# Four 16-bit products of constants in each round of two small networks, in a graph kernel on one core

**Profile.** How to read it: one execution, slowest core, us unless ns; L and a number is a source line. 1 busy time by engine, 2 the same in 40 slices (tenths; PEclk the granted TensorE clock), 3 DMA queues, 4 the chain that set the end, 5 groups by cost and what they waited for, 6 DMA issues and landing times. The chain is left out here.

```text
span 8214.2 us, 73646 instructions
## 1 busy us (share of the span) xinstructions
PE 2704.7 (33%) x11024; PEld 1969.5 (24%) x11024; DVE 4020.3 (49%) x11951; ACT 1100.9 (13%) x2510; POOL 6050.4 (74%) x5912
## 2 busy tenths in 40 slices
PE   5653200000000000000000111489766665666698
PEld 1110000000000000000000011377655555555576
DVE  7866533333333333333333565477433333334588
ACT  0000000000000000000000000245323222222344
POOL 5777777777777777777777777774777777776676
PEclk9855555555555555555555555555555566565555
DMA  3323222222222222222222222343222222222343
GB/s 98 114 73 65 60 48 51 52 54 53 48 53 48 53 56 50 50 51 53 52 49 53 52 49 62 82 113 101 45 36 36 36 36 36 36 36 30 73 96 86
DMA packets 630815, 477.18 MB, mean 58 GB/s; under 512 B 364276, under 2 KB 503892, under 8 KB 630206
## 3 DMA queue, kind: packets, MB, share of 16 engines
q0 software_dynamic: 233648, 193.41, 16.9%
q1 hardware_dynamic: 389016, 249.67, 10.3%
q10 hardware_dynamic: 7990, 32.53, 1.2%
HBM read 280.39 MB, written 213.90 MB: 60 GB/s over the span
## 5 line engine op out<-in xcount | busy, mean ns | idle before, releaser
L644 POOL DMA_INDIRECT got<-run_sums,idx x3920 | 3782.8, 965 | 1221.4 <-issue 1196.2
L1044 DVE SCALAR_TENSOR_TENSOR sums<-sums,same,got 128x64 f32<-128x64 f32 x3920 | 1119.3, 286 | 529.2 <-DVE got L1116 174.8
L1114 DVE TENSOR_TENSOR got<-got,weight 128x256 f32<-128x256 f32 x882 | 375.1, 425 | 1874.1 <-DMA got<-run_sums,idx 1874.0
L1446 PE MATMUL ps<-sums,carry_sel 128*128 128x64 f32 x20 | 6.9, 447 | 3660.6 <-DVE sums L1044 3660.6
L1446 PEld LDWEIGHTS ps<-sums,carry_sel 128*128 128x128 f32 x20 | 5.0, 310 | 3663.7 <-DVE sums L1044 2153.4
L716 POOL DMA_INDIRECT aggr_src<-xw,m_add x392 | 654.7, 1670 | 181.1 <-issue 120.0
L1533 PEld LDWEIGHTS ps<-mean_h,xw 128*128 128x128 f32 x3136 | 598.2, 293 | 145.8 <-issue 145.8
L788 ACT ACTIVATE xw<-xw 128x1792 f32<-128x1792 f32 x14 | 23.5, 1682 | 4539.5 <-DMA xw<-xp 4539.5
L1533 PE MATMUL ps<-mean_h,xw 128*128 128x1 f32 x3136 | 607.0, 323 | 0.0
L703 POOL DMA_INDIRECT xw<-x,m_src x392 | 392.8, 1002 | 222.3 <-issue 118.5
L644 POOL DMA_INDIRECT got<-in_x,idx x392 | 393.9, 1005 | 173.8 <-issue 118.8
(11 more groups left out here) (199 smaller groups left out, 5856.9 us busy)
## 6 DMA issues: line engine op xcount, KB each, us to landing
run_sums<-sums SPq DMA_DIRECT2D x980, 128.0 KB, 2.1
got<-run_sums,idx POOLq DMA_INDIRECT x3920, 2.6
xw<-x SPq DMA_DIRECT2D x98, 256.0 KB, 2.7
hot_src<-src_hi_rows ACTq DMA_DIRECT2D x28, 448.0 KB, 3.7
xw<-xp SPq DMA_DIRECT2D x14, 896.0 KB, 7.2
x<-sums SPq DMA_DIRECT2D x14, 896.0 KB, 4.5
aggr_src<-xw SPq DMA_DIRECT2D x49, 256.0 KB, 2.3
xw<-edge_attr SPq DMA_DIRECT2D x196, 64.0 KB
```

Source lines behind the costliest of these rows:

```text
L644: pool.indirect_dma_start(got[b][:, t, :], None, table, OFF(ap=idx[b][:, t:t + 1], axis=0)).then_inc(gathered[b][t // CH], 16)
L1044: V.scalar_tensor_tensor(sums[b][:, t, :], prev, same[:, ds(g * U + t, 1)], got[b][:, t, :], ALU.mult, ALU.add).then_inc(scanned, 1)
L1114: V.tensor_tensor(rows_c, rows_c, bc(weight9[:, at], D), ALU.mult).then_inc(scaled, 1)
```

**Starting point.**

| | before |
|---|---|
| time, median of 3 runs | 8208.84 us (8208.32 to 8209.45) |
| the profiled execution's own time | 8215.9 us |
| its span | 8214.2 us |
| mean granted clock of TensorE | 0.544 |
| PE busy | 2704.7 us (33%) |
| DVE busy | 4020.3 us (49%) |
| ACT busy | 1100.9 us (13%) |
| POOL busy | 6050.4 us (74%) |

**Reference program.**

```python
def step(h, _):                                    # 10 times
    msgs = h[edge_src] * edge_weight[:, None]
    agg = jax.ops.segment_sum(msgs, edge_dst, num_segments=N_NODES)
    return (1.0 - ALPHA) * agg + ALPHA * x

def _mlp(x, layers):                               # widths 128, then 64
    for W, b, g, beta in layers:
        x = _layernorm(jax.nn.relu(x @ W + b), g, beta)
    return x

s, r, e = [senders, receivers], [receivers, senders], [edges, edges]
h_nodes  = _mlp(nodes, self_layers)
messages = _mlp(concat([nodes[s], e]), msg_layers)
aggr     = segment_sum(messages, r, N_NODES)
out      = _mlp(h_nodes + eps * h_nodes + aggr, node_layers)

x = _layernorm(x + propagation(x))
x = _layernorm(x + graph_network(x))
```

**Modification.** A new function makes four 16-bit products of the two constants into PSUM bank 7, with no semaphore of its own. TensorE calls it in every round of the self network and of the node network, between the hidden layer and the mean squares. Nothing reads what it writes.

```diff
+            def dense():
+
+                for k in range(4):
+                    M(ps[7][:, 0:T], hi_iota[:, :], lo_iota[:, :], start=k == 0, stop=k == 3)
+
             def norm_self_round(i, c, r, b):
                 if r is not None:
                     if live(r, NROUNDS):
@@
                     second_layer(SELF, r - 1, 1 - b)
                     hidden(SELF, r, b)
+                    dense()
                     hidden_squares(SELF, r - 1, 1 - b)
@@
                 second_layer(NODE, r - 1, 1 - b)
                 hidden(NODE, r, b)
+                dense()
                 hidden_squares(NODE, r - 1, 1 - b)
```

**After the run.** The edit hardly moved the run time (+0.26%).

The changed kernel takes 8231.01 us (median of 9 runs, 8222.55 to 8238.1), the kernel before beside it 8210.85 us (9 runs, 8206.13 to 8214.07). The ratio is 1.0026, 95% interval 1.0016 to 1.0035: slower by 20 us, where no change was forecast.

What follows compares the result with a forecast made beforehand. GpSimd was taken to bound both networks, the node round staying at 10.7 us; with the clock raised, TensorE would have slack for the products' at most 1.7 us a round. Hence no change: 8208 us, range 8175 to 8255.

Steps and rivals of the forecast that it cites:

- GpSimd bounds the self network's rounds as well, at 11.4 us: Self network: GpSimd taken as saturated, 149.7 of 150 us, about 11.4 us a round, with TensorE busy 9.6 us.
- In the node network GpSimd sets 10.7 us a round: Node network: eight gathers a round at 1.34 us each on GpSimd make 10.7 us, the round's period.
- The products raise the clock for part of each round: Both networks: four products right behind the hidden layer's 2.1 us raise TensorE's clock for part of each round, 60%.
- the clock was taken to have fallen with TensorE at 33% busy: TensorE's clock: stayed full through 16-bit products at 86% busy, fell to half at 33% busy.
- The case told as the way to slower: Clock stays half: node round 11.6 us against 10.7, 42 us, self a few; 8255 us; slower by over 0.2%: 0.35.

**Why the prediction was wrong.**

The main cause of the 20 us: the products hold TensorE for 1.28 us a round, mostly at the lower clock, and in the self network most rounds are TensorE's own, back to back. Such a round went from 9.77 to 10.90 us where the clock stayed low; with the products in the self network alone the kernel took 8233.58 us against 8219.6 us, +14.0 us, and with them in the node network alone 8224.01 us, +4.4 us.

- **"GpSimd bounds the self network's rounds as well, at 11.4 us": the step that failed.** From this followed that added time on TensorE would cost the self network nothing but in the few rounds behind the last gathers. The bound was read from GpSimd's busy time and issue gaps, which fill 149.7 of 150 us. Busy without a gap isn't the same as setting the pace. GpSimd's gathers of that stage ran ahead of the self rounds: the last one started 466 us behind the first self round in the kernel before, in the changed one and in one whose products were replaced by three one-column products, while seven self rounds (from the 12th to the 33rd, a mean of three groups) took 80.1, 81.9 and 85.8 us. The self rounds fell behind, and the gathers did not. Nor was the cost kept to the rounds behind the last gather: of the 9.8 us, 7.0 had arisen by then. From 5670 to 5760 us GpSimd is nearly idle, while TensorE is not. The kernel before, busy PE, PEld, DVE, ACT, POOL, clock:

```profile
5670.00:5760.00 90.00, 85.47 (x347) 70.74 (x347) 63.42 (x130) 44.14 (x99) 6.93 (x7) 0.50 0.26 82
```

  The 1.8 us that TensorE seemed to have to spare in a mean round (11.4 less 9.6) was for the most part one wait of about 10 us in seven rounds, for the load of the next group's rows; the waits in the other rounds came to little. Here are the waits of TensorE from 5300 to 5600 us, before and after (us in total, times, longest):

```profile
PE ps L1507 <- DMA xw<-x: 34.8, 4, 10.3
PE ps L1519 <- DVE xw L1206: 1.6, 5, 0.7
```

```profile
PE ps L1507 <- DMA xw<-x: 27.5, 3, 9.6
PE ps L1519 <- DVE xw L1206: 9.9, 8, 2.7
```

  The window holds one such wait less after; the longest hardly shrank, 10.3 to 9.6 us, and with the one-column products it was still 8.5 us. So it took up little of the products' time: it comes after the rounds rather than hiding them. The waits for VectorE (L1206) grew from 1.6 to 9.9 us; each stands within 7 us behind the start of a raised stretch, where TensorE gets to the hidden layer before its input is ready.

- **"In the node network GpSimd sets 10.7 us a round": right.** A round rose by 0.18 us, from 10.74 to 10.92 us, where the clock stayed low, since TensorE then needs a little more than the gathers; with a raised stretch it was 10.66 us. The whole network took 526.8 us against 523.0 us, and 523.3 us with the products there alone.

- **"The products raise the clock for part of each round": right in kind, too much in size.** A raised stretch began in 17 of 46 self rounds and in 19 of 47 node rounds, and the mean clock was 0.55 and 0.56. It did matter: with three one-column products that hold TensorE nearly as long, the clock stayed at 0.50 and the kernel was 55.6 us slower instead of 20. Some 25 us of that difference are the clock's (17 self rounds, each 1.34 us shorter than the others, are 23 us), and that wasn't enough. With eight products nearly every round had its stretch, and the kernel was still 16.8 us slower, because the products grew with it. One reading behind this step was wrong: the clock was taken to have fallen with TensorE at 33% busy, but it had fallen before that window, for the most part in windows where TensorE was 65% and 54% busy (busy PE, clock, DMA share, GB/s):

```profile
300.00:350.00 50.00, 32.59 (x108) 0.81 0.46 140
350.00:400.00 50.00, 26.99 (x74) 0.53 0.43 123
```

- **The case told as the way to slower**, a clock that stays at half, had the node network's round go to 11.6 us and pay 42 us in all, and the self network a few. It took a product at 0.41 us; back to back, four took 1.28 us, 0.32 each, and a round grew by 1.13 us. The node network paid 3.8 us and, even with no raised clock, 6.4 us; the self network paid the most. That the kernel did come out slower, and inside the range given, does not bear this case out: its cost was placed in the network that paid the least, and the product's price was too high.

The Trainium skill, page "TensorE: Matmul & The Clock Gate", section "What's actually happening", describes the lower clock as the default, which activity releases, and its table has two states, 1.2 and 2.4 GHz. The traces agree on the two: every stretch of the record is at 0.50 or 1.00. The same page's table under "Why this matters for your kernels" advises to keep TensorE busy continuously to reach the full clock. With the one-column products TensorE was busy 200 of 200 us in the node network, and the clock stayed at 0.50 throughout; the measurement decides: in this kernel a TensorE that was busy without a break did not get the full clock.

What stays open: why the clock rises behind some groups of four products and not behind others. The rounds look alike in the trace.

**What to carry to other kernels.**

An engine that is busy without a gap in a stretch need not bound it: look whether its queue ends with the stage or runs ahead of it, and read the rounds one by one, since a mean slack of 1.8 us can be one wait of 10 us and six rounds with next to none. Work added to raise TensorE's clock has to be paid at the lower clock first; it can gain only where TensorE is the bound, and only if the clock gives back more than the added work costs. Test such a change against a stand-in that takes as long and leaves the clock alone: it separates the price (here 55.6 us) from what the clock gives back (some 25 us, when the stand-in's own longer rounds are taken off).

**What the runs showed of the hardware that was not expected.**

- TensorE can be busy 200 of 200 us with 32-bit products and weight loads and still be granted only 1.2 GHz (0.50).
- A raised clock behind the four products falls back while TensorE is busy (1.00 at 5768 us, 0.57 in the microsecond behind it, busy 1.00 in both).
- Eight products cost the kernel no more than four (+16.8 us against +20 us, each against the kernel before beside it), since raised stretches began in 84 of 93 rounds instead of in 36.
